# A recommendation tower on one core: ten selected tables, two gather slots, unrolled halves, one extraction per span

### What does this kernel compute?

```python
e = jnp.stack([tbl_0[ids[:, 0]], tbl_1[ids[:, 1]], ..., tbl_26[ids[:, 26]]], axis=1)   # 2048 x 27 x 128
interactions = jnp.einsum('bfd,bgd->bfg', e, e).reshape(B, 27 * 27)
x = interactions[:, TRIL_IDX]                                                       # 351 pairs
z = jnp.concatenate([r_bottom_mlp_out, x], axis=1)
h = jnp.concatenate([z, r_bottom_mlp_out], axis=1)                                  # 607 columns
h = jnp.maximum(h @ W_top1 + b_top1, 0.0)                                           # 512
h = jnp.maximum(h @ W_top2 + b_top2, 0.0)                                           # 256
y = h @ W_top3                                                                      # 1
```

### What was edited?

Ten tables are selected instead of eight (the eight of 1000 rows, and two of 1250), four at a time where they have one size; 17 are gathered, 272 indirect DMAs instead of 304, into two tile buffers instead of four, and GpSimd waits for each group of three or four tables by itself. All halves are straight code. TensorE's order within a half becomes: selection, transposes and products of the first tile, first dense layer of the half before, then the second tile with the other layers among it. The products use 108 weight columns (4 x 27) instead of 128, and one ScalarE instruction takes each span of eight products out of PSUM whole, where four took its diagonal blocks. The products are stored, and loaded back as pairs, by tile instead of by half; four stores take the diagonal blocks. The diff is cut to these parts.

```diff
-TILES = 4
-SELECTED = 8
-OH_RING = 4
+SELECTED = 10
+RING = 3
+TILE_SLOTS = 2
...
+    HALVES = B // HALF
+    TILES = 2 * HALVES
...
+    NGR = -(-NGA // 4)
+    GROUPS = [list(range(g * NGA // NGR, (g + 1) * NGA // NGR)) for g in range(NGR)]
...
+        of_shape = [i for i in range(NSEL) if select_tables[i].shape[0] == rows]
+        FOURS += [(of_shape[a:a + 4],) + table_chunks(rows) for a in range(0, len(of_shape), 4)]
...
-            body(0, True)
-            with eng.Fori(1, ROUNDS) as r:
-                body(r, False)
-            last(HALVES - 1)
...
         @block.sync
-            def finish(m, par, packs):
-                sp.dma_start(bot[:, par, :, :], row(bottom_v, m)).then_inc(bot_loaded[par], 16)
-                sp.wait_ge(extracted_dve, (m + 1) * (GRAM_HALF // 2))
-                sp.wait_ge(extracted_act, (m + 1) * (GRAM_HALF // 2))
-                dst = row(grams, m)
-                sp.dma_start(dst.rearrange("s f g n -> (s f) g n"), inter[:, :, :]).then_inc(stored, 16)
-                sp.wait_ge(stored, (m + 1) * 16)
-                load_packs(sp, dst, par, packs)
...
+            def store(t):
+                sp.wait_ge(extracted, (t + 1) * GRAMS)
+                for q in range(QUADS):
+                    sp.dma_start(grams[t, q, 1:NF, :, :], inter[q * NF + 1:(q + 1) * NF, q * NG:(q + 1) * NG, :]).then_inc(stored, 16)
+                sp.wait_ge(stored, 16 * QUADS * (t + 1))
+            for h in range(HALVES):
+                if h + 1 < HALVES:
+                    sp.wait_ge(onehot_ready, (h + 1) * NOH)
+                    sp.dma_start(ids_bc[:, :, :], sel_ids[h + 1].to_broadcast([P, NSEL, HALF])).then_inc(ids_bc_loaded, 16)
+                store(2 * h)
+                if h:
+                    sp.wait_ge(packed_split, CH * h)
+                load_packs(sp, 2 * h, PACKS, packs_loaded)
+                if h + 1 < HALVES:
+                    is_filled(sp, "bottom", h)
+                    sp.dma_start(bot[:, :, :], bottom_v[h + 1]).then_inc(bot_loaded, 16)
+                store(2 * h + 1)
+                load_packs(sp, 2 * h + 1, PACKS if h + 1 < HALVES else PACKS[0::3], packs_loaded)
...
         @block.gpsimd
-            def body(r, first):
-                for t in range(TILES):
-                    if not first:
-                        pool.wait_ge(ids_ready, (r - 1) * TILES + t + 1)
-                        pool.wait_ge(rows_ready, ((r - 1) * TILES + t + 1) * NGR)
-                        pool.sem_inc(slots_taken, 1)
-                    idx = ids_all if first else ids_now
-                    for g, features in enumerate(GROUPS):
-                        for f in features:
-                            pool.indirect_dma_start(
-                                out=emb[:, t, f, :], out_offset=None, in_=gather_tables[f],
-                                in_offset=bass.IndirectOffsetOnAxis(ap=idx[:, t, f:f + 1].bitcast(U32), axis=0),
-                            ).then_inc(gathered[t][g], 16)
-
+            for t in range(TILES):
+                if t == 2:
+                    pool.wait_ge(ids_loaded[1], 16)
+                for g, features in enumerate(GROUPS):
+                    if t >= TILE_SLOTS:
+                        is_filled(pool, "rows", t - TILE_SLOTS, g)
+                    for f in features:
+                        pool.indirect_dma_start(
+                            out=emb[:, t % TILE_SLOTS, f, :], out_offset=None, in_=gather_tables[f],
+                            in_offset=bass.IndirectOffsetOnAxis(ap=ids_all[:, t, f:f + 1].bitcast(U32), axis=0),
+                        ).then_inc(gathered[t % TILE_SLOTS][g], 16)
+            pool.wait_ge(packed_split, CH * (HALVES - 1))
+            pool.wait_ge(stored, 16 * QUADS * TILES)
+            load_packs(pool, TILES - 1, PACKS[2::3], packs_pool)
...
         @block.tensor
...
-                        last = nc.tensor.matmul(gram[:, n % 2, j, 0:QUADS * NG], four.rearrange("d s f -> d (s f)"),
+                        last = nc.tensor.matmul(gram[0:ROWS, n % 2, q, 0:COLS], four.rearrange("d s f -> d (s f)"),
                                                 four[:, :, 0:NG], start=True, stop=True)
...
-            def body(r, first):
-                for h in range(2):
-                    for kind, j in FEATURE_STEPS:
-                        (select if kind == "select" else rows)(r, h, j)
-                    products(r, first, h, 0)
-                    if h or not first:
-                        bottom_rows(r + h - 1, 1 - h, results(r, h) + FT_HALF, MLP_BANK[h])
-                    products(r, first, h, 1)
-                    if h or not first:
-                        top(2 * r + h - 1, results(r, h) + FT_HALF, MLP_BANK[h])
-
+            for h in range(HALVES):
+                for j in range(len(FOURS)):
+                    select(h, j)
+                rows(2 * h)
+                products(2 * h, range(GRAMS))
+                if h:
+                    mlp1(h - 1)
+                bottom_rows(h)
+                rows(2 * h + 1)
+                if h:
+                    mlp2(h - 1)
+                products(2 * h + 1, range(2))
+                if h:
+                    mlp3(h - 1)
+                products(2 * h + 1, range(2, GRAMS))
+            mlp1(HALVES - 1)
+            mlp2(HALVES - 1)
+            mlp3(HALVES - 1)
...
-        def extract(eng, copy, done, r, first, h, n):
-            eng.wait_ge(grammed, (2 * r + h) * GRAM_HALF + n + 1)
-            if h or not first:
-                eng.wait_ge(stored, (2 * r + h) * 16)
-            at = n * SPAN
-            for s in range(QUADS):
-                own = slice(QS * s, QS * (s + 1))
-                last = copy(inter[own, :, at:at + SPAN],
-                            gram[own, n % 2, :, s * NG:(s + 1) * NG].rearrange("f j g -> f g j"))
-            last.then_inc(done, 1)
...
+        def rows_out(eng, copy, t, g):
+            f, k = GROUPS[g][0], len(GROUPS[g])
+            is_filled(eng, "rows", t, g)
+            copy(embT[:, t % 2, :, f:f + k],
+                 bank("rows", t, g)[:, 0:k * P].rearrange("d (f n) -> d n f", n=P)).then_inc(freeing("rows", t, g), 1)
         @block.vector
...
+            tables = 0
+            for h in range(HALVES):
+                for n in range(NOH):
+                    if h == 0 and ONEHOTS[n][1] == 0:
+                        for _ in FOURS[ONEHOTS[n][0]][0]:
+                            split_table(tables)
+                            tables += 1
+                    one_hot(h, n)
+                for g in range(1, NGR, 2):
+                    rows_out(dve, nc.vector.tensor_copy, 2 * h, g)
+                if h:
+                    split_packed(h - 1)
+                else:
+                    split_w1_bottom()
+                    split_w1()
+                split_bottom(h)
+                for g in range(1, NGR, 2):
+                    rows_out(dve, nc.vector.tensor_copy, 2 * h + 1, g)
+            split_packed(HALVES - 1)
         @block.scalar
...
+            def extract(t, u):
+                n = t * GRAMS + u
+                act.wait_ge(grammed, n + 1)
+                if t:
+                    act.wait_ge(stored, 16 * QUADS * t)
+                nc.scalar.copy(inter[0:ROWS, :, u * SPAN:(u + 1) * SPAN],
+                               gram[0:ROWS, n % 2, :, 0:COLS].rearrange("f q g -> f g q")).then_inc(extracted, 1)
...
+            for h in range(HALVES):
+                if h:
+                    act.wait_ge(grammed, 2 * h * GRAMS)
+                for j in range(len(FOURS)):
+                    select_out(h, j)
+                for g in range(0, NGR, 2):
+                    rows_out(act, nc.scalar.copy, 2 * h, g)
+                extract(2 * h, 0)
+                if h:
+                    round_packed(h - 1)
+                for u in range(1, GRAMS):
+                    extract(2 * h, u)
+                if h:
+                    relu1(h - 1)
+                round_bottom(h)
+                for g in range(0, NGR, 2):
+                    rows_out(act, nc.scalar.copy, 2 * h + 1, g)
+                if h:
+                    relu2(h - 1)
+                for u in range(GRAMS):
+                    extract(2 * h + 1, u)
+                    if h and u == 1:
+                        result(h - 1)
+            last = HALVES - 1
+            act.wait_ge(packed_split, CH * last)
+            act.wait_ge(stored, 16 * QUADS * TILES)
+            load_packs(act, TILES - 1, PACKS[1::3], packs_loaded)
+            round_packed(last)
+            relu1(last)
+            relu2(last)
+            result(last)
```

More of the change, by code:

```diff
@@ L47, in dlrm_tower @@
     NF = NGA + NSEL
-    ROUNDS = B // ROUND
+    HALVES = B // HALF
+    TILES = 2 * HALVES
     PAIRS = NF * (NF - 1) // 2
-    NG = NF - 1
     H1, H2 = w_top1.shape[1], w_top2.shape[1]
     M1, M2 = H1 // P, H2 // P
[L53 to L58, removed]
+    QN = HALF // QUADS
```

(232 more changed lines are left out.)

338 lines of the change are left out of this document (115 added, 223 removed).

### What does the profiler show before the change?

One profiled execution on the slowest core, in us unless ns is written; L12 is line 12 of the kernel. 1 busy time (PEld: TensorE's weight loads), 2 busy tenths in 40 slices (PEclk: granted clock), 3 DMA queues, 4 the chain that ended last, 5 costly groups with the idle time before them and its releaser, 6 DMA issues.

```text
span 757.8 us, 8707 instructions
## 1 busy us (share of the span) xinstructions
PE 410.9 (54%) x2912; PEld 378.7 (50%) x2912; DVE 199.6 (26%) x454; ACT 188.3 (25%) x345; POOL 301.3 (40%) x320
## 2 busy tenths in 40 slices
PE   2724101019720796207972079720897208999998
PEld 2714101019720796107961078610896108989896
DVE  4820100018200362003620036200371003733540
ACT  3240000002500235002350023500334002363643
POOL 6877777700377005760057600476005750000002
PEclk9965555559965799557995579955798557999999
DMA  8831111101211112111121111211112111111111
GB/s 230 223 106 52 55 54 52 52 10 58 91 52 53 51 28 90 53 45 46 28 88 52 48 43 29 87 52 48 45 26 90 55 42 45 26 55 59 68 45 20
DMA packets 32824, 46.43 MB, mean 61 GB/s; under 512 B 21516, under 2 KB 24138, under 8 KB 31652
## 3 DMA queue, kind: packets, MB, share of 16 engines
q0 software_dynamic: 10096, 20.06, 9.4%
q1 hardware_dynamic: 19280, 15.94, 6.8%
q10 hardware_dynamic: 3428, 10.16, 3.6%
HBM read 39.31 MB, written 6.82 MB: 61 GB/s over the span
## 4 chain that ended last, share of the span: by engine, by line
another core or an unknown queue 43%; PE 38%; POOL 6%; issue 4%; ACT 3%; DVE 2%; DMA 2%; SPq 1%; DVEq 0%; ACTq 0%
PE gram L339 14%; PE work L313 12%; POOL emb L281 6%; PE work L377 3%; ACT embT L557 2%; PE work L366 2%; PE work L368 2%; PE work L367 2%; PE work L326 2%; DVE inter L412 2%; SPq L214 1%; PE work L383 1%; DMA packed<-grams 1%; DMA grams<-inter 0%
## 5 line engine op out<-in xcount | busy, mean ns | idle before, releaser
L281 POOL DMA_INDIRECT emb<-in_tbl,ids_now x228 | 215.5, 945 | 298.5 <-PE work L326 230.5
L339 PE MATMUL gram<-embT 128*128 128x104 f32 x1024 | 151.2, 318 | 293.9 <-DVE inter L412 190.6
L339 PEld LDWEIGHTS gram<-embT 128*128 128x128 f32 x1024 | 146.8, 232 | 301.9 <-issue 134.0
L412 DVE COPY inter<-gram 32x208 f32<-32x208 f32 x128 | 47.4, 370 | 383.3 <-remote 323.2
L438 DVE TENSOR_SCALAR onehot<-ids_bc,row_idf 125x512 fp32r<-125x512 int32 x260 | 123.3, 488 | 67.5 <-PE work L313 66.4
L412 ACT COPY inter<-gram 32x208 f32<-32x208 f32 x128 | 41.3, 323 | 395.6 <-remote 273.5
L313 PE MATMUL work<-onehot,tab_hi 125*128 125x256 f32 x512 | 126.6, 288 | 17.3 <-DVE onehot L438 17.0
L313 PE MATMUL work<-onehot,tab_lo 125*128 125x256 f32 x512 | 125.4, 286 | 0.0
L313 PEld LDWEIGHTS work<-onehot,tab_hi 125*128 125x128 f32 x512 | 99.9, 195 | 20.5 <-issue 16.7
L313 PEld LDWEIGHTS work<-onehot,tab_lo 125*128 125x128 f32 x512 | 100.0, 195 | 0.0
L281 POOL DMA_INDIRECT emb<-in_tbl,ids_all x76 | 79.3, 1043 | 25.7 <-issue 22.9
(11 more groups left out here) (36 smaller groups left out, 150.8 us busy)
## 6 DMA issues: line engine op xcount, KB each, us to landing
ids_bc<-in_sel_ids ACTq DMA_DIRECT2D x8, 1024.0 KB
grams<-inter SPq DMA_DIRECT2D x8, 832.0 KB, 3.4
emb<-in_tbl,ids_now POOLq DMA_INDIRECT x228
inter<-in_tbl SPq DMA_DIRECT2D x3, 448.0 KB
packed<-in_tbl SPq DMA_DIRECT2D x3, 448.0 KB
emb<-in_tbl,ids_all POOLq DMA_INDIRECT x76
ids_bc<-in_sel_ids SPq DMA_DIRECT2D x1, 1024.0 KB
bot<-in_bottom SPq DMA_DIRECT2D x8, 128.0 KB, 2.1
```

Source lines behind the costliest of these rows:

```text
L281: pool.indirect_dma_start(out=emb[:, t, f, :], out_offset=None, in_=gather_tables[f], in_offset=bass.IndirectOffsetOnAxis(ap=idx[:, t, f:f ...
L339: last = nc.tensor.matmul(gram[:, n % 2, j, 0:QUADS * NG], four.rearrange("d s f -> d (s f)"), four[:, :, 0:NG], start=True, stop=True)
L412: last = copy(inter[own, :, at:at + SPAN], gram[own, n % 2, :, s * NG:(s + 1) * NG].rearrange("f j g -> f g j"))
```

### How fast was the old version?

| | before |
|---|---|
| median of 3 runs | 762.27 us (755.78 to 762.36) |
| profiled execution: its own time | 759.86 us |
| profiled execution: its span | 757.8 us |
| mean granted TensorE clock | 0.761 |
| busy: TensorE | 410.9 us (54%) |
| busy: GpSimd | 301.3 us (40%) |
| busy: VectorE, ScalarE | 199.6 us (26%), 188.3 us (25%) |
| chain of waits: unknown releaser | 43% |
| chain of waits: TensorE | 38% |

### Faster or slower?

Run time went down by 8.8%.

The changed kernel takes 703.2 us (median of 10 runs, 688.5 to 708.7) against 758.82 us before (10 runs, 753.53 to 763.32). The ratio is 0.9121, 95% interval 0.906 to 0.9182: about 9% faster. (The ratio is taken over those runs of each kernel that lie within 1.5% of its fastest, so it is not the ratio of the two medians.) The profiled execution of the changed kernel, 706.27 us with a span of 704.4 us, is near the upper end of its runs; differences of 1 or 2% are not read from it.

A forecast was written before the change was run, and what follows sets the result against it. The prediction took an alternation, not an engine, as the bound: gathers and compute nearly one after the other. First half 120, six halves of 72, last half 52 and tail 25 summed to 629 us, range 545 to 715 us.

The forecast's parts named there:

- The first half: Start of the kernel: first burst 34 gathers instead of 114, some 99 us shorter; end at 120 us instead of 177.
- The mechanism: Within each half: extraction stops during a gather burst, so gathers and compute run nearly one after the other, 90.7 us.
- the forecast that the kernel gets faster: Whole kernel: 629 us, with chances of 0.87 faster, 0.05 within 1%, 0.08 slower.
- The step that was mis-sized: Each of six halves with gathers beside them: 72 us, between 52 at full overlap and some 91 at none.
- The last half and the tail: End of the kernel: 52 us for a half without gathers, then 25 us after the last products.
- two more selected tables: Per half: 168 matmuls out of 128, 20.4 us instead of 15.55; gathers take 42.3 us of GpSimd instead of 47.3.
- Extraction in fewer pieces: Extraction in each half: it moves off VectorE and pieces per engine become fewer; no size given.
- The prediction's way to a slower kernel: Per half: both bursts stop an engine throughout, tiles arrive late with two slots; 97 us, kernel 780; chance of slower 0.08.

### Why the prediction came out right, and where its sum was off

**The main cause.** While GpSimd issues gathers back to back (one every 1.25 us), all other engines come nearly to a stop, in the middle halves of the run from about 9 us into a burst to 3 us behind its end (in 15.5 us TensorE got 7 matmuls through, VectorE nothing). The kernel's time is therefore the issue time of the gathers plus the work that falls outside the stops, and the change shortens and splits the bursts. With the gathers from the third tile on replaced by zero writes on GpSimd the changed kernel took 467.35 us, 51.0 us per half (256 samples) instead of 83.4; with about 1 us of zero writes put behind each of these gathers, and every gather kept, it took 636.44 us. Both show the stop to be the gathers' own, and the second that it goes with their pace.

**What gave the 9%.** 53.4 us in the profiled executions. The first half gave 44.3 of it. It had 114 gathers without a pause, to 153.8 us; two buffers let 34 out, and the next 34 from 78.2 to 124.4 us. With the first burst lengthened by 38 gathers (four buffers instead of two, with eight tables selected in both) the first half took 46.7 us longer, which shows an effect of that size. The five halves behind it gave 53.6 us, and the half before the last cost 34.8 us, because a tile's gathers now run one half ahead and not two: with four buffers that half took 44.7 us instead of 82.1. The last half with its tail cost 9.6 us.

**The mechanism** (a stop tied to the burst, gathers and work one after the other) was right, and so was the forecast that the kernel gets faster. The measured 703.2 us lies in the stated range of 545 to 715 us, but 12 us below its upper end: 629 us would have been 133 us less than the 762.27 us known then, and the medians differ by 55.6 us. That the time falls in the range owes as much to the width of the range as to the sum.

**The step that was mis-sized** is the half. The prediction put it between full overlap of gathers and work (52 us) and none (91 us), at 72 us, without a reason for the middle. It measured 83.4 us (132.90 to 633.17 us, six halves). Issue of 34 gathers, 42.3 us, and 51.0 us of work at full clock overlap by 9.9 us, net of what a lower clock costs, and not by some 20. Six times 11.4 us is 68 of the 75 us between 629 and the 704.4 us of the span. The trace before already showed that 8.0 us of a burst pass before the stop; for two bursts that gives 16 us of overlap and, as an estimate, 42.3 + 52.2 - 16, some 78 us. What the other 5 us are wasn't measured alone. The stretch behind each stop runs at a granted clock of 0.50, the lower of TensorE's two levels (1.2 of 2.4 GHz), or 0.67, partly at that level, and 32 products took 6.06 us there and 3.23 us at the end of the kernel. With both tiles gathered in one burst, so with one such beginning and one such stretch, the half took 86.6 us, 3 us more and not 8.

**The other terms.** The first half was taken to end at 120 us and ended at 132.9. The last half and the tail were taken as 77 us and took 71.2. That two more selected tables move as much work to TensorE (4.9 us a half) as they take from GpSimd (5.0 us) was in the sum, and with eight tables the ratio was 0.9118 against 0.9121: nothing gained or lost. Extraction in fewer pieces was listed without a price; with four instructions instead of one the ratio was 0.9142 (0.9065 to 0.922), so that their number gives nothing that can be measured. The prediction's way to a slower kernel was that both short bursts stop an engine from end to end and rows come late with two buffers, 97 us per half and 780 us in all. Both bursts do stop the engines, but not from end to end; and late rows don't set the middle halves: with eight tables selected they took 84.2 us with two buffers and 83.7 us with four.

**What stays open.** Of the 10.7 us that each of the five middle halves gained, some 3 are the split of the burst; the two tables and the number of extraction instructions give none. The rest is in what was not undone alone: the order of work on TensorE, its 108 weight columns, extraction off VectorE, stores and pack loads by tile, straight code instead of a loop. And what it is that gathers at 1.25 us exhaust isn't shown. Their packets move from 2 or 3 us behind the first issue until 1.2 us behind the end of the last, so that the writing of their descriptors and the moving of their rows can't be told apart for most of a stop. But the stop outlasts the last packet, by 1.7 us before the change (247.89 to 249.62 us), 1.9 us after it (175.93 to 177.84 us), and 10.7 us behind the 114 gathers (155.05 to 165.78 us); no run explains this. Engines out of instructions are not the reason: no block of instructions was loaded between 204 and 259 us before the change or between 180 and 211 us after it, and the engines resumed within both stretches. Every run on record was traced; whether the stop comes without the tracing isn't shown.

### What carries over to other kernels?

When several engines fall silent together and the releaser is unknown, look for what one other engine does in just that stretch, and take that away alone; busy shares of 40% hid here what set the pace. A burst of gathers can be worth thinning out: here, in one run, 1 us of idle work behind each made the kernel faster by 8 to 10%, though it nearly doubled GpSimd's busy time (267.7 to 510.6 us); a shorter pause wasn't tried. Before taking the middle between overlap and none, read in a stretch of the trace how much work really runs beside the other.

### What did the runs show of the hardware?

- Indirect DMAs issued every 1.25 us bring TensorE, VectorE and ScalarE nearly to a halt, in the middle halves after some 8 to 10 us (in 15.5 us 7 matmuls, no VectorE and one ScalarE instruction); at a pitch of 2.2 us there is no such halt. GpSimd's writes of zeros, as long and as dense, halt nobody: with them a half took 51.0 us.
- The Trainium skill's page "SBUF — State Buffer", section "Who interferes with whom", says that only the port pair shared by VectorE and GpSimd causes contention, and that a DMA never contends with a compute engine. Whoever reads this as "gathers leave TensorE and ScalarE alone" is contradicted by the trace: both stop too, 7 matmuls in 15.5 us. Whether SBUF ports have a part in it is not shown.
- VectorE is slower beside GpSimd's zero writes, which fits the pair that the section names: a one-hot took 0.651 us on average in the changed kernel, 0.900 us with zero writes in place of gathers and 1.118 us with both.
